# AdaLN and mixture-of-experts kernel: parts copied from SBUF to SBUF, and both ends reordered

### What does this kernel compute?

```python
# conditioned bottleneck, weights chosen by the profile id of the sample
z = relu(einsum('bsh,bhk->bsk', hidden, Wd) + bd)
y = hidden + einsum('bsk,bkh->bsh', z, Wu) + bu
cond = (y - mean(y)) * rsqrt(var(y) + EPS) * g + b
# experts
h = cond @ Wm + bm
t = h.reshape(bs * L_ * H, HD)                     # H = 8 heads, HD = 32
w = softmax(t @ expert_emb); topw, topi = top_k(w, 2)
hmid = gelu(einsum('td,edi->tei', t, W1) + b1)     # 16 experts, 128 wide
eo = einsum('tei,eio->teo', hmid, W2) + b2
comb = (take_along_axis(eo, topi[:, :, None], 1) * topw[:, :, None]).sum(1)
out = x + comb.reshape(bs, L_, d) @ Wo + bo
```

### What was edited?

Parts no longer pass through DRAM. Each `hi` and each `lo` of a half is copied by four transfers of 32 partitions and 256 columns (32 KB) into each of its two places in `parts`, 32 transfers per sample. For sample 0, ScalarE issues eight of them. For `wb` the four broadcasts of a half become one transfer of 2 MB, and the first half is loaded in four pieces in place of three. In SyncE's program the load of sample 3 moves ahead of the first route store, and the copies of a sample stand where its loads stood. On VectorE the first weighting goes ahead of `normalise(2)` and of the selection steps of sample 1, which are spread over groups 1 to 4, and the route of sample 1 is turned in group 4. At the end `project1` of the sample before the last moves from group 7 to group 5, as does the bias of the last sample's residual, and the last projection takes its terms in another order.

```diff
@@ stage, turned_in
+    if p == SAMPLES - 1 and g in (5, 7):
+        return ("project1", p - 1) if g == 5 else (None, None)
...
+def turned_in(k):
+    if k in (0, 4):
+        return k // 4
+    s = k // BLOCKS + 1
+    return s if k % BLOCKS == 5 and s > 1 and real(s) else None
@@ parts
+        def place(eng, c, part, r, rows):
+            for a in range(HPT):
+                first = 2 * HD * r + HD * part
+                eng.dma_start(parts[c][first:first + HD, a * TOK:(a + 1) * TOK].bitcast(F32),
+                              rows[HD * a:HD * (a + 1)].bitcast(F32)).then_inc(parts_placed[c], 16)
...
-            def load_parts(s, c):
-                sp.wait_ge(parts_stored[s % 2][c], 32 * (s // 2 + 1))
-                at_least(sp, hidden_done, EXPERTS * (CC * (s - 1) + c + 1))
-                src = parts_d[s, c].rearrange("l d a t -> (l d) (a t)")
-                for r in range(2):
-                    sp.dma_start(parts[c][64 * r:64 * (r + 1)].bitcast(F32), src).then_inc(parts_loaded[c], 16)
+            def place_parts(s, c):
+                sp.wait_ge(hi_ready, s)
+                sp.wait_ge(lo_ready, 2 * s + c + 1)
+                sp.wait_ge(hidden_done, EXPERTS * (CC * (s - 1) + c + 1))
+                for r in range(2):
+                    place(sp, c, 0, r, hi[s % 2][:, c])
+                    place(sp, c, 1, r, lo[s % 2][:, c])
@@ wb
-                for a in range(HPT):
-                    first = (c * HPT + a) * EXPERTS
-                    src = route_d[s, first:first + EXPERTS].rearrange("(b e) t -> b (e t)", b=1).to_broadcast([HD, GROUPS * COLS])
-                    sp.dma_start(wb[c][HD * a:HD * (a + 1)].rearrange("p g t -> p (g t)"), src).then_inc(wb_loaded[c], 16)
+                first = c * HPT * EXPERTS
+                rows = route_d[s, first:first + HPT * EXPERTS].rearrange("(a b e) t -> a b (e t)", a=HPT, b=1)
+                sp.dma_start(wb[c][:].rearrange("p g t -> p (g t)"), rows.to_broadcast([HPT, HD, GROUPS * COLS])).then_inc(wb_loaded[c], 16)
@@ SyncE's program
             load_sample(2)
-            store_first_parts()
-            load_parts(0, 0)
-            load_parts(0, 1)
-            store_parts(1)
+            place_first_parts()
+            load_sample(3)
             store_route(0)
             load_first_wb()
-
             load_wb(0, 1)
-            load_sample(3)
-            load_parts(1, 0)
+            place_parts(1, 0)
             store_route(1)
             load_wb(1, 0)
             load_sample(4)
-            store_parts(2)
             for p in range(1, SAMPLES):
                 if p >= 2:
                     store_out(p - 2)
-                load_parts(p, 1)
+                place_parts(p, 1)
                 load_wb(p, 1)
                 if real(p + 4):
                     load_sample(p + 4)
-                if real(p + 2):
-                    store_parts(p + 2)
                 if real(p + 1):
-                    load_parts(p + 1, 0)
+                    place_parts(p + 1, 0)
                     store_route(p + 1)
                     load_wb(p + 1, 0)
@@ ScalarE
                     nc.scalar.activation(hi[0][:, c], hT[0][:, c], ACT.Identity).then_inc(first_hi_ready, 1)
+                    if c == 0:
+                        act.wait_ge(first_hi_ready, 1)
+                        place(act, 0, 0, 1, hi[0][:, 0])
+                act.wait_ge(lo_ready, 1)
+                place(act, 0, 1, 1, lo[0][:, 0])
@@ VectorE
                     if k == 1:
-                        choose(1, *STEPS[0])
-                        normalise(2)
-                        choose(1, *STEPS[1])
                         weight(0, 0)
                         weight(0, 1)
-                    elif k > 1 and real(p + 1 + (g > 4)):
+                        normalise(2)
+                    if 0 < k < 5:
+                        choose(1, *FIRST_STEPS[g])
+                    elif k > 4 and real(p + 1 + (g > 4)):
                         choose(p + 1 + (g > 4), *STEPS[g])
+                    if k == 4:
+                        keep_route(1)
@@ TensorE's last projection
             def finish_projection():
+                take(("last", 0))
+                pe.wait_ge(summed, SUMS * (CC * SAMPLES - 1))
+                project_last(mixT[(SAMPLES - 1) % 2][:, 0], 0, start=True)
                 pe.wait_ge(weighted, 2 * LAST - 1)
                 for j in range(2):
                     project_last(wout[:, GROUPS - 1, j * TOK:(j + 1) * TOK], 1)
+                for t in range(T2):
+                    pe.wait_ge(last_paired, t + 1)
+                    project_rows(last_pair, t, 1)
                 pe.wait_ge(summed, SUMS * (CC * SAMPLES - 1) + SUMS - 2)
-                project_last(mixT[(SAMPLES - 1) % 2][:, 1], 1)
-                project_last(last_pair, 1, stop=True)
+                for t in range(T2):
+                    project_rows(mixT[(SAMPLES - 1) % 2][:, 1], t, 1, stop=True).then_inc(last_projected, 1)
```

More of the change, by code:

```diff
@@ L36 @@
 SUMS = 2 * GROUPS
+PLACES = 16 * 4 * HPT
 FIRST_PAIR = ((None, None), ("up", 2), ("turn", 2), ("heads0", 2), ("heads1", 2), ("logits", 2), ("up", 3), (None, None))
+FIRST_STEPS = {1: (5, 9), 2: (9, 13), 3: (13, 19), 4: (19, 19)}
 STEPS = {5: (0, 3), 6: (3, 4), 7: (4, 5), 0: (5, 8), 1: (8, 10), 2: (10, 13), 3: (13, 15), 4: (15, 19)}
@@ L99, in ring_order @@
             small(next(uses) % 4, key)
-        if k == 0 or (k % BLOCKS == 5 and real(k // BLOCKS + 1)):
-            key = ("route", 0 if k == 0 else k // BLOCKS + 1)
+        if turned_in(k) is not None:
+            key = ("route", turned_in(k))
             if small_stages(k):
@@ L116, in sem @@
             return ctx.enter_context(nc.semaphore(name))
-        parts_d = nc.dram_tensor("parts_scratch", (SAMPLES, CC, 2, HD, HPT, TOK), F32, kind="Internal").ap()
         route_d = nc.dram_tensor("route_scratch", (SAMPLES, HE, TOK), F32, kind="Internal").ap()
@@ L187, in build @@
         head_consts, w1_loaded, tail_consts = sem("head_consts"), sem("w1_loaded"), sem("tail_consts")
-        parts_stored = [[sem(f"parts_stored{i}{c}") for c in range(CC)] for i in range(2)]
         route_stored, out_stored = sem("route_stored"), sem("out_stored")
-        parts_loaded = [sem(f"parts_loaded{i}") for i in range(CC)]
+        parts_placed = [sem(f"parts_placed{i}") for i in range(CC)]
         wb_loaded = [sem(f"wb_loaded{i}") for i in range(CC)]
-        wb_group = [sem(f"wb_group{g}") for g in range(3)]
+        wb_group = [sem(f"wb_group{g}") for g in range(GROUPS)]
         emb_loaded = sem("emb_loaded")
@@ L257, in load_sample, with place_first_parts @@
                 load_profile(s)
-            def store_parts(s):
-                sp.wait_ge(hi_ready, s)
[L261 to L272, removed]
-            def load_parts(s, c):
-                sp.wait_ge(parts_stored[s % 2][c], 32 * (s // 2 + 1))
-                at_least(sp, hidden_done, EXPERTS * (CC * (s - 1) + c + 1))
-                src = parts_d[s, c].rearrange("l d a t -> (l d) (a t)")
+            def place_first_parts():
+                sp.wait_ge(first_hi_ready, 1)
+                place(sp, 0, 0, 0, hi[0][:, 0])
+                sp.wait_ge(lo_ready, 1)
+                place(sp, 0, 1, 0, lo[0][:, 0])
+                sp.wait_ge(first_hi_ready, 2)
+                sp.wait_ge(lo_ready, 2)
+                for r in range(2):
+                    place(sp, 1, 0, r, hi[0][:, 1])
+                    place(sp, 1, 1, r, lo[0][:, 1])
+            def place_parts(s, c):
+                sp.wait_ge(hi_ready, s)
+                sp.wait_ge(lo_ready, 2 * s + c + 1)
+                sp.wait_ge(hidden_done, EXPERTS * (CC * (s - 1) + c + 1))
                 for r in range(2):
-                    sp.dma_start(parts[c][64 * r:64 * (r + 1)].bitcast(F32), src).then_inc(parts_loaded[c], 16)
+                    place(sp, c, 0, r, hi[s % 2][:, c])
+                    place(sp, c, 1, r, lo[s % 2][:, c])
             def store_route(s):
@@ L289, in load_wb @@
                     sp.wait_ge(weighted, 2 * k + 2)
-                for a in range(HPT):
-                    first = (c * HPT + a) * EXPERTS
-                    src = route_d[s, first:first + EXPERTS].rearrange("(b e) t -> b (e t)", b=1).to_broadcast([HD, GROUPS * COLS])
-                    sp.dma_start(wb[c][HD * a:HD * (a + 1)].rearrange("p g t -> p (g t)"), src).then_inc(wb_loaded[c], 16)
+                first = c * HPT * EXPERTS
+                rows = route_d[s, first:first + HPT * EXPERTS].rearrange("(a b e) t -> a b (e t)", a=HPT, b=1)
+                sp.dma_start(wb[c][:].rearrange("p g t -> p (g t)"), rows.to_broadcast([HPT, HD, GROUPS * COLS])).then_inc(wb_loaded[c], 16)
             def load_first_wb():
                 sp.wait_ge(route_stored, 16)
[L297 to L301, removed]
+                for g in range(GROUPS):
+                    rows = route_d[0, 0:HPT * EXPERTS].rearrange("(a b e) t -> a b (e t)", a=HPT, b=1)
```

(35 more changed lines are left out.)

### What did one profiled run look like?

The page is one execution under the profiler, slowest core; times in us unless marked ns, Lnnn a source line. Parts: engine busy times, 40 slices in busy tenths (PEclk is TensorE's granted clock), DMA queues, the critical chain, the costliest instruction groups (busy, mean ns, idle before and its releaser), DMA issues.

```text
span 667.2 us, 14928 instructions
## 1 busy us (share of the span) xinstructions
PE 634.7 (95%) x5740; PEld 403.8 (61%) x5740; DVE 536.9 (80%) x1070; ACT 555.3 (83%) x570; POOL 401.1 (60%) x388
## 2 busy tenths in 40 slices
PE   4667999989999999999999999999999999999998
PEld 2444656656666666666666666666666666665655
DVE  1875688878988989898898989888898988978444
ACT  1463898969898989989898988888988888999994
POOL 2314466646666757666675666667666666666564
PEclk9888999989999999999999999999999999999999
DMA  7669199796949779595968869595886859395940
GB/s 202 194 167 209 40 223 177 180 223 166 224 132 230 189 162 218 144 213 153 221 173 190 216 140 218 142 224 153 204 212 141 182 131 220 92 221 120 210 92 33
DMA packets 39737, 116.48 MB, mean 175 GB/s; under 512 B 5746, under 2 KB 26610, under 8 KB 35442
## 3 DMA queue, kind: packets, MB, share of 16 engines
q1 hardware_dynamic: 39666, 115.52, 73.1%
HBM read 100.82 MB, written 14.68 MB: 173 GB/s over the span
## 4 chain that ended last, share of the span: by engine, by line
PE 84%; DMA 7%; SPq 3%; issue 2%; ACT 2%; DVE 1%; POOL 1%; DVEq 0%; POOLq 0%; ACTq 0%
PE psum L874 34%; PE psum L883 32%; PE psum L842 4%; PE psum L810 4%; PE psum L779 3%; PE psum L824 2%; PE psum L788 2%; DMA xT<-in_xt 2%; DMA wb<-route_scratch 2%; ACT hid L495 1%; DMA route_scratch<-routeT 1%; SPq L265 1%; PE psum L801 1%; SPq L301 1%; DMA parts<-parts_scratch 1%
## 5 line engine op out<-in xcount | busy, mean ns | idle before, releaser
L495 ACT ACTIVATE hid<-psum,b_s 128x1024 f32<-128x1024 f32 x512 | 530.9, 1121 | 70.4 <-PE psum L874 70.4
L403 POOL TENSOR_TENSOR total<-total,wout 128x512 f32<-128x512 f32 x190 | 247.8, 1304 | 152.8 <-DVE wout L684 138.5
L874 PE MATMUL psum<-parts,w_s 128*128 128x512 f32 x1024 | 289.8, 423 | 11.4 <-DVE wout L684 8.9
L684 DVE SCALAR_TENSOR_TENSOR wout<-psum,b_s,wb 128x256 f32<-128x256 f32 x512 | 220.8, 478 | 86.5 <-PE psum L883 82.8
L883 PE MATMUL psum<-hid,w_s 128*32 128x256 f32 x4096 | 249.1, 383 | 0.0
L874 PEld LDWEIGHTS psum<-parts,w_s 128*128 128x128 f32 x1024 | 186.4, 191 | 68.6 <-ACT hid L495 18.0
L883 PEld LDWEIGHTS psum<-hid,w_s 128*32 128x32 f32 x4096 | 120.4, 110 | 114.7 <-ACT hid L495 45.2
L398 POOL TENSOR_TENSOR total<-wout 128x512 f32<-128x512 f32 x32 | 41.3, 1290 | 50.0 <-DVE wout L684 49.8
L810 PE MATMUL psum<-ynT,wm_s 128*128 128x256 f32 x128 | 37.4, 420 | 1.6 <-DVE ldiff L580 1.6
L385 POOL TENSOR_TENSOR lo<-hT,hi 128x256 fp32r<-128x256 f32 x32 | 23.6, 759 | 23.9 <-ACT hi L462 23.4
L842 PE MATMUL psum<-wo_s,mixT 128*128 128x256 f32 x120 | 33.9, 405 | 0.0
(11 more groups left out here) (61 smaller groups left out, 418.4 us busy)
## 6 DMA issues: line engine op xcount, KB each, us to landing
wb<-route_scratch SPq DMA_DIRECT2D x124, 512.0 KB, 8.9
parts<-parts_scratch SPq DMA_DIRECT2D x64, 256.0 KB, 6.3
xT<-in_xt SPq DMA_DIRECT2D x16, 256.0 KB, 12.9
pf<-in_prof SPq DMA_DIRECT2D x16, 256.0 KB, 12.0
xin<-in_x SPq DMA_DIRECT2D x16, 256.0 KB, 13.1
parts_scratch<-hi SPq DMA_DIRECT2D x32, 128.0 KB
parts_scratch<-lo SPq DMA_DIRECT2D x32, 128.0 KB
out_rows<-fin SPq DMA_DIRECT2D x15, 256.0 KB, 5.9
```

Of the source, the lines that this page charges most:

```text
L403: nc.gpsimd.tensor_tensor(total[:], total[:], wout[:, g, h * HALF:(h + 1) * HALF], ALU.add).then_inc(summed, 1)
L495: nc.scalar.activation(hid[k % 2][:, j], hidden_banks(n), ACT.Gelu, bias=b1_s[:, e:e + 1]).then_inc(gelu_done, 1)
L684: last = nc.vector.scalar_tensor_tensor(out=wout[:, g, at:at + TOK], in0=expert_bank(k, h)[:, j * TOK:(j + 1) * TOK], scalar=b2_s[:, e:e + 1],
L874: last = nc.tensor.matmul(hidden_banks(n)[:, cols], w1_s[:, e], parts[c][:, cols], start=True, stop=True)
```

### What were the times without the change?

| what | value |
|---|---|
| median of 3 runs | 669.31 us (666.48 to 670.17) |
| the profiled execution's own time | 668.97 us |
| its span | 667.2 us |
| PE busy | 634.7 us, 95% |
| ACT busy | 555.3 us, 83% |
| DVE busy | 536.9 us, 80% |
| POOL busy | 401.1 us, 60% |
| bytes moved by DMA | 116.48 MB, 73.1% of 16 engines' span on the hardware queue |
| granted clock, mean | 0.982 |

### What was predicted before the run?

The prediction took TensorE to set the pace between the ends, so time could change only where it idles, at the two ends. Terms 3.5 + 5 + 1 + 2 + 2 = 13.5 us off 669.3 gave 656.0 us, range 650.0 to 662.5.

### Did it help?

Slower: a run takes 88.0% more time than it did.

The changed kernel takes 1263.03 us (1252.15 to 1271.98, 4 runs) against 669.74 us before: the ratio is 1.880, with a 95% interval of 1.864 to 1.897. It was forecast at 656 us.

A forecast was written before the change was run, and what follows sets the result against it.

The forecast's parts named there:

- The step that failed: Between the ends TensorE sets the pace, so moving parts differently costs and gives nothing there if SyncE keeps up.
- The rival named in the prediction: SyncE's small issues slow to about 1 us, parts and wb late, about 686 us; slower by over 0.5%: 0.04.
- The gains forecast at the ends: Savings at the start and end, where TensorE stands idle: 13.5 us in all.
- Parts straight from SBUF to SBUF: Start: one of two DMA hops dropped, first hidden matmul about 4 us earlier, mostly swallowed waiting for the first weighting.
- The first weighting 3.5 us earlier: Start: the first weighting moves ahead of normalise and selection steps, counted as 3.5 us.
- The input of sample 3's down projection asked for earlier: Start: TensorE's 4.85 us idle for this projection is gained by moving its load ahead, 5 us.
- the warmer stretch: Start, around sample 3's down projection: less cramped work and a warmer clock give 1 us.
- The `wb` of sample 2 no longer behind slow stores: Start: sample 2's wb load, 10.36 us on the chain, came behind slow part stores; without them 2 us gained.
- The end, 2 us: End: small projections moved from before the last expert matmuls, and the sum last in the last projection, give 2 us.

### Why was the prediction wrong?

**The step that failed** is that between the ends nothing changes as long as SyncE keeps up. From this it followed that the time could change at the two ends only. It judged the moving of parts alone. The loads of the routing weights `wb` were also changed there, four broadcasts of one head each merged into one with the four heads outermost, and this got no term and no price. It is the main cause of the whole measured loss: with `wb` loaded by head again and everything else as changed the kernel took 658.21 us, and the kernel before with only these loads merged took 1293.94 us. By the packet records of the traces four packets of a merged load were in flight at a time, at a DMA share of 0.26 to 0.27 and 66 to 70 GB/s (90 GB/s and 0.22 in a stretch of another load, 614 to 620 us); with the load by head there were sixteen, at 0.98 and 205 GB/s. With two heads outermost there were two, a share of 0.13 and a kernel of 1839 us. In the changed kernel TensorE waited 527 us for a weighting that itself waited 506 us for `wb`.

The row that should have warned was on the page before: 124 `wb` loads of 512 KB, more than half of all bytes moved, at 8.9 us to landing, and a DMA share of 0.81 to 0.82 in the steady part. Whoever changes these transfers has little room: a sample lasts 38.5 us and two halves must land in it. On a quarter of the engines they took 68.6 us. The change was described as one of the parts, and the prediction followed the description and not the bytes.

The Trainium skill, "DMA: Bandwidth & Descriptors", section "Why a DMA increments its semaphore by 16 and not by 1", states how many DMA engines one transfer gets: the largest number up to 16 that divides the slowest dimension above one of both sides. That gives 4, 2 and 16 for the shapes here, and the packets in flight (4, 2 and 16) and the shares of 0.27, 0.13 and 0.98 agree. The same page's table "Rules for kernel authors" warns of a small outermost dimension. It also asks for transfers of 1 MiB and more for bandwidth; here one of 2 MB with four outermost ran at a third to under a half of the rate of four of 512 KB with 32 outermost, so the shape comes before the size.

**The rival named in the prediction**, SyncE falling behind with 32 issues per sample at about 1 us each and a time of 686 us, was not it. A copy takes 0.63 us from one issue to the next, so 32 take 20 us of SyncE per sample, above the 17 us forecast. With `wb` loaded by head, SyncE keeps up through the steady part, and a sample takes the same 38.5 us as before. In the changed kernel the issues did slow down, four copies taking up to 15 us, but as a consequence: they stood behind a `wb` load. The slow issues were not what limited it either: the next `wb` load, once issued, sent its first packet only 7.5 us later (median), 0.9 us before the last packet of the one ahead had ended, and the kernel before with merged loads and no copies was no faster.

**The gains forecast at the ends** can be judged in the kernel with `wb` by head, which took 11.2 us off (658.21 against 669.45; by the interval 8.4 to 13.1) where 13.5 were forecast. This is how far the weighting of a group is ahead of the kernel before in the two traces:

| weighting of group | before, us | with wb by head, us | ahead, us |
|---|---|---|---|
| 0 | 48.10 | 47.92 | 0.2 |
| 3 | 71.16 | 64.02 | 7.1 |
| 15 | 128.74 | 121.02 | 7.7 |
| 24 | 176.19 | 164.46 | 11.7 |
| 104 | 560.88 | 549.36 | 11.5 |
| 126 | 655.97 | 646.32 | 9.7 |
| 127 (last) | 659.76 | 648.28 | 11.5 |

- Parts straight from SBUF to SBUF, the first hidden matmul 4 us earlier: it was 1.06 us (30.56 against 31.62), and it gave nothing, as expected. The saved hop is spent on issuing: copies go out one by one, 2.5 us for four on either queue. ScalarE issues until 26.22, so it makes `ynT` at 26.27 in place of 24.24; TensorE waits 3.46 us for that, and then has the parts without a wait.
- The first weighting 3.5 us earlier: mis-sized, it was 0.2 us. The `wb` load it needs was issued at 43.70 in place of 39.50, since SyncE was busy with 24 copies and the load of sample 3 first, so VectorE waited 4.90 us for the load in place of having other work.
- The input of sample 3's down projection asked for earlier, 5 us, and 1 us for the warmer stretch: near in their sum, 6.9 us between groups 0 and 3. From 60 to 80 us the granted clock was 1.00 in place of 0.83; the two shares were not taken apart.
- The `wb` of sample 2 no longer behind slow stores, 2 us: right in kind, at double the size forecast: the stretch from group 15 to 24 gave 4.0 us, all of it at groups 16 and 17, the first of sample 2.
- The end, 2 us: the last expert matmuls came 1.8 us earlier against the rest, but the last two outputs then came 5.08 us behind the last weighting in place of 4.36. Net 1.1 us.
- A loss without a term: between groups 104 and 126 the lead shrinks by 1.9 us. It drops at groups 116 and 124, the first of their halves, where VectorE waits 0.79 and 4.10 us for `wb`. Each of these loads comes after 16 copies in SyncE's order: the last was issued 12.6 us behind the output store ahead of it, before 4.3 us.

The start rows of the kernel with `wb` by head, by timeline, for the second of these points:

```profile
39.29 0.44 SPq L297 DMA_DIRECT2D route_scratch<-routeT  x1
...
43.70 5.43 SPq L315 DMA_DIRECT2D wb<-route_scratch  x12
47.92 1.66 DVE L696 SCALAR_TENSOR_TENSOR wout<-psum,b_s,wb 128x256 f32<-128x256 f32 x4 [4.90 <-DMA wb<-route_scratch]
```

and near its end, for the last one, the weighting of group 124, and in the chain of waits the two loads:

```profile
638.42 1.66 DVE L696 SCALAR_TENSOR_TENSOR wout<-psum,b_s,wb 128x256 f32<-128x256 f32 x4 [4.10 <-DMA wb<-route_scratch]
```

```profile
592.30 10.84 DMA wb<-route_scratch
...
627.58 10.76 DMA wb<-route_scratch
```

So the reordering and the copies came within 2.3 us of the forecast, but in part by luck: the first weighting fell short by 3.3 us and the end by about 1, a loss of 1.9 us had no term, and the `wb` of sample 2 gave 2 us too much. Merging the `wb` loads in the same diff cost 604.8 us (1263.03 less 658.21).

### What carries over to other kernels?

Before costing a change of transfers, list every one that the diff touches with its bytes, and write its outermost count beside it. Merging transfers is no saving if the merged one has a small count outermost: an outermost count of four cut the engines here to a quarter, while each issue that the merging saved costs 0.42 us on a queue with time to spare. In the profile the sign is a DMA share near a simple fraction (0.27, 0.13) while one load runs that everything waits for, and the test is to undo that load alone.

### What did the runs show of the hardware that was not expected?

- The same four engines moved the same load at two rates. With `wb` merged, 16 KB packets took a median of 1204 ns in the loads of the first halves and 667 ns in those of the second. This was not other traffic alone: from 570 to 578 us only 16 KB packets were in flight, with a median of 1231 ns, and from 614 to 620 us too, with 612 ns (13.3 and 26.8 GB/s per engine). With sixteen engines on a load it was 1280 and 1284 ns in the two halves, 12.8 GB/s per engine. So losing three quarters of the engines made a half 3.0 to 3.6 times as long and not 4 times. What sets the packet's length was not tried and stays open.
- A copy of 32 KB between two places in SBUF takes SyncE 0.59 us to issue, more than a `wb` transfer of 512 KB by head, 0.42 us.
- A starving TensorE pays twice. In a wait of the changed kernel, with no matmul in any of these windows, the granted clock was 0.93 from 590 to 592 us and 0.50 from 592 to 596 us, the lower of its two levels (1.2 GHz, the full one is 2.4), and over the kernel the same matmul work was busy 706.0 us in place of 634.7.
